# Scan preparation and scan loop in one block, and an eighth of x spread by TensorE, in a vision tower kernel

## The chip, the cores and the metric

One core of a Trainium2 chip runs the whole kernel in one launch. The metric is the device time of one execution in microseconds; the lower the better.

## What is computed

The reference takes 16 images of 3 x 96 x 96 and runs a small vision tower: patch tokens (37 per image with the class token, width 192), a selective scan, a mixture of experts, attention, and a second mixture of experts, each added to the residual. The change touches the selective scan alone. Cut to that:

```python
xz = x @ W_in                              # (16, 37, 192) @ (192, 768)
xp, z = jnp.split(xz, 2, axis=-1)          # 384 channels each
Bm, Cm = jnp.split(xp @ W_x, 2, axis=-1)   # 64 states each
dt = jax.nn.softplus(xp @ W_dt + b_dt)
A = -jnp.exp(A_log)
# per image, over its 37 tokens, for 384 channels and 64 states:
#   h = exp(dt * A) * h + (dt * x) * B ;  y = sum over the states of h * C
y = _selective_scan(xp, dt, A, Bm, Cm) + xp * D
y = y * jax.nn.silu(z)
return y @ W_out
```

All in float32; inside the kernel `dt` travels as three bfloat16 parts.

## The kernel before

Engines run programs of their own, in order, and wait on counting semaphores; the order of each program is written out by hand. TensorE is PE, VectorE DVE, ScalarE ACT, GpSimd POOL, and SyncE (SP) issues the transfers.

`build_scan_block` has two blocks, one after the other.

**The preparation** (lines 470 to 623) holds the 592 tokens (16 images of 37) in the columns and four groups of 96 channels (`KI` = 4). After the layer norm PE projects x in both token halves (L537), DVE copies it (L590), PE projects dt, B, C and z (`project`, L529). dt's softplus goes over the full width per channel group: bias (L598) and minus-absolute value (L601) on DVE, Exp (L559) and Ln (L562) on ACT, a correction term on DVE and POOL (L604, L511), the sums and the product with x on DVE (L610 to L614), and the split into three parts over ACT, POOL and DVE (L570, L514, L574, L623). ACT then takes Silu of z (L583). SP stores dt * x to DRAM as `x_rows` (L484), and the block ends when that has landed.

**The loop** (lines 669 to 869) runs 128 steps: 16 images of 8 steps. A step has 24 of 192 channels for each of two halves, so 128 partitions (2 halves of 64 states) by 24 x 37 = 888 columns. For step n of image b:

- SP stores the dt rows of an image (`bc_rows`, L673), loads them back in another order (`rows_bc`, L680), and loads x broadcast over 64 partitions for each half (`load_half`, L666): four loads of two steps per half and image. The last one leaves out the last half step: those 444 columns come as four short rows (`x_short`, L682) that PE spreads.
- PE spreads dt over the partitions into one of three pairs of PSUM banks (`spread`, L716), allowed once scan n - 3 is done. At step 2 it spreads the short x (`spread_x`, L723), at steps 1 to 4 it sums the states of the image before with C (`sums`, L737), at step 5 it turns the result (`turn_y`, L747).
- ACT takes the exponential of the spread in place (L807); at step 2 it copies C and the next B (L789, L783), after the exponential of step 3 the spread x (`copy_x`, L800), after that of step 5 the sums (`copy_y`, L794).
- POOL multiplies x by B (L834), and at step 0 gates the result of two images before with Silu (`gate_y`, L823).
- DVE scans (L857): the exponentials times the state plus POOL's product, along the columns; after scan 6 it adds the turned sums (`take_y`, L848).

At the end PE projects with `W_out` in two token halves and DVE adds to the residual (L865).

Of the kernel before, what the change touches and what calls it, by code (L numbers as in the profile page):

```python
# [5 lines left out]

# [16 lines left out]
T = N + 1  # L23
# [377 lines left out]
def build_scan_block(nc, A, sem, sb_in, bank, g):  # L401

    h, ident, over, ones, eps, V = (g[n] for n in ("h", "ident", "over", "ones", "eps", "V"))
    pair = g["pair"]
# [5 lines left out]
    HG2 = GRP // 2  # L410
    HC = HG2 * T
    C4 = STEPS // 2
    XR = 64
    CG, CT = 4, 10
    TP = CG * CT
    TILES = CT * 33
    bc_d = nc.dram_tensor("bc_rows", [B, ROWS, P, T], BF16).ap()
    x_d = nc.dram_tensor("x_rows", [B, KI, P, T], F32).ap()
    with ExitStack() as ctx:
# [6 lines left out]

# [5 lines left out]
        w_out = sb("w_out", [P, KI, D])  # L432

        s_wout = sem("wout_loaded")

        with ExitStack() as ctx2:
            sb2 = sb_in(ctx2)
            w_in = sb2("w_in", [P, K, 2 * DI])
            w_b = sb2("w_b", [P, KI, 2, NS])
            w_c = sb2("w_c", [P, KI, 2, NS])  # L440
            w_dt = sb2("w_dt", [P, KI, DI])
            xp = sb2("xp", [P, KI, TOK])
            v = sb2("v", [P, KI, TOK])
            e = sb2("e", [P, KI, TOK])
            l = sb2("l", [P, KI, TOK])
            dt = sb2("dt", [P, KI, TOK])
            dtx = l

            s_w = sem("scan_weights")
            s_sel = sem("sel_set")  # L450
            s_ae = sem("a_exp")
            s_cz = sem("c_zeroed")
            s_pj = sem("proj_done")
            s_evd = sem("proj_copied_dve")
            s_eva = sem("proj_copied_act")
            s_abs = sem("dt_abs")
            s_exp = sem("dt_exp")
            s_ln = sem("dt_ln")
            s_lo = sem("dt_low")
            s_cor = sem("dt_corr")  # L460
            s_sum = sem("dt_logsum")
            s_dt = sem("dt_ready")
            s_dtx = sem("dtx_ready")
            s_z0 = sem("dt_zeroed")
            s_xst = sem("x_stored")
            s_hi = sem("part_hi")
            s_r1 = sem("part_r1")
            s_mid = sem("part_mid")
            L = dict(g["norm"], base=LN_SCAN)
            with nc.Block() as block:  # L470
                @block.sync
                def _(sp):
                    sp.dma_start(w_in[:, :, :], A["L0_attn_W_in"].rearrange("(k p) d -> p k d", p=P)).then_inc(s_w, 16)
                    sp.dma_start(w_dt[:, :, :], A["L0_attn_W_dt"].rearrange("(k p) d -> p k d", p=P)).then_inc(s_w, 16)
                    wx = A["L0_attn_W_x"].rearrange("(k p) d -> p k d", p=P)
                    for u in range(2):
                        sp.dma_start(w_b[:, :, u, :], wx[:, :, 0:NS]).then_inc(s_w, 16)
                        sp.dma_start(w_c[:, :, u, :], wx[:, :, NS:2 * NS]).then_inc(s_w, 16)
                        sp.dma_start(a_neg[u * NS:(u + 1) * NS, :],
                                     A["L0_attn_A_log"].rearrange("(n a) -> n a", a=1)).then_inc(s_w, 16)  # L480
                    sp.dma_start(w_out[:, :, :], A["L0_attn_W_out"].rearrange("(k p) d -> p k d", p=P)).then_inc(s_wout, 16)
                    for m in range(KI):
                        sp.wait_ge(s_dtx, m + 1)
                        sp.dma_start(x_d[:, m, :, :].rearrange("b p t -> p b t"),  # L484
                                     dtx[:, m, :].rearrange("p (b t) -> p b t", t=T)).then_inc(s_xst, 16)
                    sp.wait_ge(s_xst, 16 * KI)

                @block.gpsimd
                def _(pool):
                    pool.memset(c_diag[:, :, :], 0.0).then_inc(s_cz, 1)  # L490
                    pool.memset(sel[:, :, :], 0.0).then_inc(s_sel, 1)
                    pool.memset(sel_x[:, :], 0.0).then_inc(s_sel, 1)
                    pool.wait_ge(s_sel, 2)
                    for half in range(2):
                        sv = sel_x[XR:XR + KI, half * NS:(half + 1) * NS]
                        pool.affine_select(out=sv, in_=sv, compare_op=ALU.not_equal, fill=1.0,
                                           base=-(2 * half + 1), pattern=[[0, NS]], channel_multiplier=1).then_inc(s_sel, 1)
                    n = 4
                    for part in range(3):
                        for half in range(2):  # L500
                            for g in range(2):
                                sv = sel[32 * g:32 * g + ROWS, :, half * NS:(half + 1) * NS]
                                pool.affine_select(out=sv, in_=sv, compare_op=ALU.not_equal, fill=1.0,
                                                   base=-(part * KI + 2 * half), pattern=[[-1, 2], [0, NS]],
                                                   channel_multiplier=1).then_inc(s_sel, 1)
                            n += 2
                            pool.wait_ge(s_sel, n)
                    for m in range(KI):

                        pool.wait_ge(s_lo, m + 1)  # L510
                        pool.tensor_tensor(dt[:, m, :], e[:, m, :], dt[:, m, :], ALU.subtract).then_inc(s_cor, 1)  # L511
                    for m in range(KI):
                        pool.wait_ge(s_hi, m + 1)
                        pool.tensor_tensor(v[:, m, :], dt[:, m, :], parts[:, 0, m, :], ALU.subtract).then_inc(s_r1, 1)  # L514

                @block.tensor
                def _(pe):
                    layer_norm_pe(pe, L, h, sq, over[:, :], TOK)
                    pe.wait_ge(s_w, 8 * 16)

                    def project(grp, lhs, rhs, kk, width):
                        if grp >= 4:
                            if grp - 4 <= 8:
                                pe.wait_ge(s_evd, grp - 3)
                            else:
                                pe.wait_ge(s_eva, grp - 12)
                        for p, (a, b) in enumerate(HALVES):
                            for k in range(kk):
                                mm = pe.matmul(bank(2 * (grp % 4) + p)[0:width, 0:b - a], lhs[:, k, :], rhs[:, k, a:b], start=(k == 0), stop=(k == kk - 1))  # L529
                        mm.then_inc(s_pj, 1)  # L530


                    pe.wait_ge(L["out"], L["base"] + 2)
                    for p, (a, b) in enumerate(HALVES):
                        for m in range(KI):
                            for k in range(K):
                                mm = pe.matmul(bank(2 * m + p)[0:P, 0:b - a], w_in[:, k, m * P:(m + 1) * P], xn[:, k, a:b],  # L537
                                               start=(k == 0), stop=(k == K - 1))
                            if p:
                                mm.then_inc(s_pj, 1)  # L540
                    pe.wait_ge(s_evd, KI)
                    for m in range(KI):
                        project(KI + m, w_dt[:, :, m * P:(m + 1) * P], xp, KI, P)
                    project(8, w_b[:, :, :, :].rearrange("p k u n -> p k (u n)"), xp, KI, 128)
                    project(9, w_c[:, :, :, :].rearrange("p k u n -> p k (u n)"), xp, KI, 128)
                    for m in range(KI):
                        project(10 + m, w_in[:, :, DI + m * P:DI + (m + 1) * P], xn, K, P)

                @block.scalar
                def _(act):  # L550
                    layer_norm_act(act, L, xc, sq, eps, TOK)
                    act.wait_ge(s_w, 8 * 16)
                    act.activation(a_neg[:, :], a_neg[:, :], ACT.Exp).then_inc(s_ae, 1)
                    act.wait_ge(s_ae, 1)
                    act.mul(a_neg[:, :], a_neg[:, :], -1.0).then_inc(s_ae, 1)

                    for m in range(KI):
                        act.wait_ge(s_abs, m + 1)
                        act.activation(e[:, m, :], e[:, m, :], ACT.Exp).then_inc(s_exp, 1)  # L559
                    for m in range(KI):  # L560
                        act.wait_ge(s_exp, m + 1)
                        act.activation(l[:, m, :], e[:, m, :], ACT.Ln, bias=1.0).then_inc(s_ln, 1)  # L562
# [106 lines left out]
        with nc.Block() as block:  # L669
            @block.sync  # L670
            def _(sp):
# [20 lines left out]
                for b in range(B):  # L692
# [6 lines left out]
                    if b + 2 < B:  # L699
                        store(b + 2)  # L700
# [1005 lines left out]
```

## Time and profile before

| what | us |
|---|---|
| time, median of 3 runs (782.13 to 787.94) | 786.2 |
| the profiled execution, its own time | 787.75 |
| its span, first to last instruction | 785.9 |
| scan block in it, 43.8 to 395.2 | 351.4 |
| loop in it, first scan's start to last scan's end | 263.0 |

PE's mean granted clock is 0.756 of full speed over the span. To read the rows: a line of the timeline gives start, busy time, engine, line, operation, operands, the count of merged instructions, and in brackets the idle time before with what ended it. The queue SPq issues transfers; the time of its line is that of the issue alone. Ends of matmuls are modelled, so of PE's rows the starts are the safer numbers.

### The profile page before, as it was taken

How to read it: one execution, taken by the hardware profiler on the slowest of the kernel's cores; microseconds unless marked ns; L12 is line 12 of the kernel's file. 1: busy time of each engine (PE TensorE's matmuls, PEld its weight loads, DVE VectorE, ACT ScalarE, POOL GpSimd, SP SyncE). 2: the span in 40 equal slices, each digit the busy share in tenths (PEclk: the TensorE clock that was granted, in tenths of full speed). 3: DMA queues.
4: the chain of work that ended last, by engine and by line, in shares of the span. 5: the costliest groups of instructions: out<-in, count | busy, mean ns of one | idle time of the engine just before them, and what ended most of it. 6: DMA issues, size and time to landing. Idle time of an engine off the chain costs nothing. (4 is left out here: it accounts for less than half of the span.)

```text
span 785.9 us, 12816 instructions
## 1 busy us (share of the span) xinstructions
PE 610.9 (78%) x5059; PEld 425.4 (54%) x5059; DVE 488.1 (62%) x592; ACT 335.4 (43%) x507; POOL 422.5 (54%) x316
## 2 busy tenths in 40 slices
PE   2859904678766887678845699999998888679997
PEld 1536601222222332223435689999995676369996
DVE  6235827999999999999437745444212372466432
ACT  1320436455565555555254404444411354464440
POOL 1030417999999999999254515445523021055451
PEclk9969955555565565565776759999996798769998
DMA  7040269999999999998062005220000000212300
GB/s 155 1 96 0 36 105 187 219 224 217 222 229 226 224 224 225 231 227 185 1 181 71 0 1 142 71 74 27 0 2 0 1 3 3 72 56 71 86 1 23
DMA packets 61753, 80.94 MB, mean 103 GB/s; under 512 B 35513, under 2 KB 50981, under 8 KB 61701
## 3 DMA queue, kind: packets, MB, share of 16 engines
q1 hardware_dynamic: 60624, 79.54, 45.3%
q10 hardware_dynamic: 1076, 0.68, 0.4%
q8 instruction: 36, 0.59, 0.3%
q14 instruction: 17, 0.13, 0.1%
HBM read 77.47 MB, written 2.73 MB: 102 GB/s over the span
## 5 line engine op out<-in xcount | busy, mean ns | idle before, releaser
L857 DVE TENSOR_TENSOR_SCAN hs<-PS,xs 128x888 f32<-128x888 f32 x128 | 247.4, 1989 | 28.3 <-ACT PS L807 20.2
L834 POOL TENSOR_TENSOR xs<-xs,bb 128x888 f32<-128x888 f32 x128 | 242.0, 1927 | 27.6 <-DMA xs<-x_rows 23.4
L1338 POOL TENSOR_TENSOR moe_hid_lo<-moe_hid,moe_hid_hi 128x592 fp32r<-128x592 f32 x72 | 109.2, 1543 | 121.6 <-ACT moe_hid_hi L1510 120.9
L807 ACT ACTIVATE PS<-PS,a_neg 128x864 f32<-128x864 f32 x128 | 122.0, 959 | 112.9 <-PE PS L716 112.6
L716 PE MATMUL PS<-rows_bc,sel 12*128 12x444 bf16 x256 | 65.5, 515 | 84.0 <-DVE hs L857 63.3
L737 PE MATMUL PS<-hs,c_diag 128*32 128x192 f32 x1184 | 109.6, 505 | 0.0
L1383 PE MATMUL PS<-moe_x_hi,moe_w_hi 128*128 128x296 f32 x288 | 89.8, 322 | 20.9 <-DVE moe_x_lo L1551 15.2
L1516 ACT ACTIVATE moe_hid<-PS,VB 128x592 f32<-128x592 f32 x72 | 54.4, 756 | 117.0 <-PE PS L1383 108.2
L1400 PE MATMUL PS<-moe_w_hi,moe_hid_hi 128*128 128x192 f32 (+1 forms) x360 | 100.8, 280 | 0.9 <-DVE moe_gT L1625 0.9
L1400 PE MATMUL PS<-moe_w_lo,moe_hid_hi 128*128 128x192 f32 (+1 forms) x360 | 100.6, 280 | 0.0
L1400 PE MATMUL PS<-moe_w_hi,moe_hid_lo 128*128 128x192 f32 (+1 forms) x360 | 100.3, 279 | 0.0
L716 PEld LDWEIGHTS PS<-rows_bc,sel 12*128 12x128 bf16 x256 | 13.4, 98 | 143.7 <-DVE hs L857 77.9
L1639 DVE SCALAR_TENSOR_TENSOR moe_acc<-PS,moe_gate,moe_acc 128x192 f32<-128x192 f32 (+1 forms) x70 | 26.5, 413 | 99.7 <-PE PS L1400 99.5
L1383 PE MATMUL PS<-moe_x_lo,moe_w_hi 128*128 128x296 f32 x288 | 86.7, 313 | 0.0
L737 PEld LDWEIGHTS PS<-hs,c_diag 128*32 128x32 f32 x1184 | 48.8, 157 | 58.3 <-issue 36.0
L1383 PEld LDWEIGHTS PS<-moe_x_hi,moe_w_hi 128*128 128x128 f32 x288 | 58.1, 202 | 22.9 <-issue 19.6
L1400 PEld LDWEIGHTS PS<-moe_w_hi,moe_hid_hi 128*128 128x128 f32 (+1 forms) x360 | 69.3, 192 | 1.3 <-DVE moe_gT L1625 1.2
L1400 PEld LDWEIGHTS PS<-moe_w_hi,moe_hid_lo 128*128 128x128 f32 (+1 forms) x360 | 69.3, 193 | 0.0
L1400 PEld LDWEIGHTS PS<-moe_w_lo,moe_hid_hi 128*128 128x128 f32 (+1 forms) x360 | 69.3, 193 | 0.0
L1383 PEld LDWEIGHTS PS<-moe_x_lo,moe_w_hi 128*128 128x128 f32 x288 | 57.9, 201 | 0.0
L1510 ACT CAST moe_hid_hi<-moe_hid 128x592 fp32r<-128x592 f32 x72 | 47.3, 679 | 0.0
L1383 PE MATMUL PS<-moe_x_hi,moe_w_lo 128*128 128x296 f32 x144 | 45.1, 313 | 0.0
(248 smaller groups left out, 813.6 us busy)
## 6 DMA issues: line engine op xcount, KB each, us to landing
xs<-x_rows SPq DMA_DIRECT2D x96, 444.0 KB, 7.9
xs<-x_rows SPq DMA_DIRECT2D x32, 333.0 KB, 6.8
moe_w<-in_L_ffn_w SPq DMA_DIRECT2D x8, 576.0 KB, 5.3
moe_w<-in_L_ffn_w SPq DMA_DIRECT2D x8, 384.0 KB, 3.4
moe_w<-in_L_ffn_w SPq DMA_DIRECT2D x16, 192.0 KB, 4.1
moe_w<-in_L_ffn_W SPq DMA_DIRECT2D x8, 288.0 KB, 3.2
img<-in_x SPq DMA_DIRECT2D x3, 576.0 KB, 6.7
moe_w<-in_L_ffn_W SPq DMA_DIRECT2D x8, 192.0 KB, 2.4
```

Of the source, the lines that this page charges most:

```text
L716: mm = pe.matmul(decay_ps(n)[:, g * HC:(g + 1) * HC], sel[r, c // C4, :], rows[r, b % 2, c % C4, :], start=True, stop=True)
L737: mm = pe.matmul(bank(6)[32 * q:32 * q + 32, 0:DI // 2], c_diag[:, b % 2, at:at + 32], hs[:, b % 2, :, t, :], start=(i == 0), stop=(i == C ...
L807: act.activation(d, d, ACT.Exp, scale=a_neg[:, 0:1]).then_inc(s_da, 1)
L834: pool.tensor_tensor(x, x, bb[:, b % 2, :].unsqueeze(1).to_broadcast([128, GRP, T]), ALU.mult).then_inc(s_u, 1)
L857: dve.tensor_tensor_scan(hs[:, b % 2, :, :, c].rearrange("p f t -> p (f t)"), decay_ps(n), xs[:, c, :], 0.0, ALU.mult, ALU.add).then_inc(s ...
L1338: pool.tensor_tensor(hid_p[s][1][:, m, :], hid[(s * MC + m) % 3][:, :], hid_p[s][0][:, m, :].bitcast(F32), ALU.subtract).then_inc(s_hlo, 1)
L1383: mm = pe.matmul(bank(2 * ((s * MC + m) % 2) + p)[:, 0:b - a], w, x, start=(n == 0), stop=(n == 4))
L1400: mm = pe.matmul(bank(4 + j)[0:c, (i % 2) * D:(i % 2 + 1) * D], hid_p[s][hi][:, m, i * 128:i * 128 + c], w2_p[s][wi][:, m, :], start=(n == ...
L1510: act.copy(hid_p[s][0][:, m, :], hid[(s * MC + m) % 3][:, :]).then_inc(s_hhi, 1)
L1516: act.activation(hid[(s * MC + m) % 3][:, :].rearrange("p (i f) -> p i f", i=2), pair(2 * ((s * MC + m) % 2)), gelu, bias=VB[:, bass.ds(ro ...
L1639: a = dve.scalar_tensor_tensor(acc[0:c, i, :], o, gs, acc[0:c, i, :], ALU.mult, ALU.add)
```

## The change

Both blocks become one. The weights and v, e and xp of the preparation move into the memory of the scan states, `l` into that of Silu; each piece of the preparation is one channel group of one token half (296 columns), and the second half's work is interleaved with the first's. DVE takes over POOL's two steps; ACT takes the absolute value and the sum with 1. x is stored by halves: the first half's pieces before the loop, the second's within images 2 to 5. z is projected in images 6 to 9 in eight jobs, Silu is taken once at step 2 of image 10, and the gates run in images 11 to 15, three in each. In the last step all of x (888 columns) comes as short rows; PE spreads it in two passes of 444 columns at steps 1 and 3, behind the sums, through bank 7, and ACT copies them at steps 2 and 4. The z jobs use the same bank. The core of the diff:

```diff
+    ORDER = (0, 2, 1, 3)
+    Z_FROM, SILU_AT, GATES_FROM = 6, 10 * STEPS + 2, 11
...
-                def load(b):
+                def load_rows(b):
+                    sp.wait_ge(s_wr[b % 2], 16 * (b // 2 + 1))
+                    from_one(sp, s_pdt, STEPS * (b - 1))
...
+                    n = COLS if j == STEPS // 2 - 1 else 2 * COLS
...
+                for i in range(KI):
+                    store_x(0, i)
+                store_rows(0)
                 load_x(0, 0)
+                load_rows(0)
+                for j in range(1, STEPS // 2):
+                    load_x(0, j)
+                store_rows(1)
+                for b in range(1, B):
+                    load_rows(b)
+                    if b + 1 < B:
+                        store_rows(b + 1)
+                    for j in range(STEPS // 2):
+                        sp.wait_ge(s_sc, STEPS * (b - 1) + 2 * j + 2)
+                        load_x(b, j)
+                    if 2 <= b < 2 + KI:
+                        store_x(1, b - 2)
...
                 for n in range(ALL):
                     b, c = divmod(n, STEPS)
                     if n + 1 < ALL:
                         spread(n + 1)
-                    if c == 2:
-                        spread_x(b)
                     if b >= 1 and 1 <= c < len(ROUNDS):
                         sums(b - 1, ROUNDS[c - 1], ROUNDS[c])
                     if b >= 1 and c == 5:
                         turn_y(b - 1)
+                    if c in (1, 3):
+                        spread_x(b, c // 2)
+                    if z_job(n) is not None:
+                        project_z(z_job(n))
...
+                def softplus_in(p, i):
+                    (a, b), m, piece = HALVES[p], ORDER[i], KI * p + i + 1
+                    act.wait_ge(s_v, piece)
+                    act.activation(e[:, m, a:b], v[:, m, a:b], ACT.Abs).then_inc(s_soft, 1)
+                    act.wait_ge(s_soft, soft(ABS, piece))
+                    act.activation(e[:, m, a:b], e[:, m, a:b], ACT.Exp, scale=-1.0).then_inc(s_soft, 1)
+                    act.wait_ge(s_soft, soft(EXP, piece))
+                    act.activation(l[:, m, a:b], e[:, m, a:b], ACT.Identity, bias=1.0).then_inc(s_soft, 1)
...
+                def copy_short(b, i):
+                    act.wait_ge(s_px, 2 * b + i + 1)
                     from_one(act, s_sc, STEPS * b)
+                    act.copy(xs[:, STEPS - 1, i * HC:(i + 1) * HC], bank(JOB_BANK)[:, 0:HC]).then_inc(s_xc, 1)
...
                     act.activation(d, d, ACT.Exp, scale=a_neg[:, 0:1]).then_inc(s_da, 1)
-                    if c == 3:
-                        copy_x(b)
...
+                    if c in (2, 4):
+                        copy_short(b, c // 2 - 1)
+                    if z_job(n - 1) is not None:
+                        copy_z(z_job(n - 1))
+                    if n == SILU_AT:
+                        act.wait_ge(s_z, 2 * KI)
+                        act.activation(silu[:, :, :], silu[:, :, :], ACT.Silu).then_inc(s_z, 1)
...
+                    if b >= GATES_FROM and c % 3 == 0 and gated <= b - 2:
+                        gate_y(gated)
+                        gated += 1
...
+                for i in range(KI):
+                    bias_dt(1, i)
+                    finish_dt(0, i)
+                    if i:
+                        rest_of_dt(0, i - 1)
+                        correct(1, i - 1)
+                    if i >= 2:
+                        part_lo(0, i - 2)
...
+                for i in range(KI):
+                    finish_dt(1, i)
+                    if i:
+                        rest_of_dt(1, i - 1)
+                    if i >= 2:
+                        part_lo(1, i - 2)
```

`z_job(n)` names a job at steps 5 and 7 of images 6 to 9. `finish_dt` is three DVE operations and a small memset, `rest_of_dt`, `correct`, `part_lo` and `bias_dt` one each; DVE's scans follow behind the second half's pieces, ACT's exponentials behind its casts.

## Rows read from the trace of the kernel before

**Rows 1.** By stretch: length, busy PE, PEld, DVE, ACT, POOL, clock, DMA share, GB/s
```profile
43.80:118.90 75.10, 49.92 (x222) 31.49 (x222) 35.12 (x50) 22.28 (x35) 22.44 (x27) 0.80 0.37 65
118.90:381.90 263.00, 194.44 (x1430) 71.34 (x1431) 250.36 (x158) 145.84 (x205) 245.17 (x142) 0.55 0.98 211
```

**Rows 2.** Timeline of the preparation, all engines
```profile
64.86 16.19 PE L529 MATMUL PS<-xp,w_dt 96*96 96x296 f32 x64 [0.86 <-DVE xp L590]
...
82.75 0.70 ACT L559 ACTIVATE e<-e 96x592 f32<-96x592 f32 x1 [3.29 <-DVE e L601]
83.46 1.28 ACT L562 ACT_TABLE_LOAD   x1
84.76 2.46 ACT L562 ACTIVATE l<-e 96x592 f32<-96x592 f32 x4
...
87.11 0.77 DVE L612 SCALAR_TENSOR_TENSOR dt<-v,l 96x592 f32<-96x592 f32 x1
...
103.75 2.32 ACT L583 ACTIVATE silu<-PS 96x592 f32<-96x592 f32 x4
106.32 0.30 SPq L673 DMA_DIRECT2D bc_rows<-parts  x1
...
111.95 0.45 SPq L682 DMA_DIRECT2D x_short<-x_rows  x1
...
117.31 1.29 PE L716 MATMUL PS<-rows_bc,sel 12*128 12x444 bf16 x6 [20.32 <-DMA x_short<-x_rows]
```

**Rows 3.** Timeline of VectorE in the loop
```profile
118.89 15.77 DVE L857 TENSOR_TENSOR_SCAN hs<-PS,xs 128x888 f32<-128x888 f32 x8 [15.65 <-ACT PS L807]
138.54 13.80 DVE L857 TENSOR_TENSOR_SCAN hs<-PS,xs 128x888 f32<-128x888 f32 x7 [3.88 <-POOL xs L834]
...
203.11 9.69 DVE L857 TENSOR_TENSOR_SCAN hs<-PS,xs 128x888 f32<-128x888 f32 x5
213.17 5.83 DVE L857 TENSOR_TENSOR_SCAN hs<-PS,xs 128x888 f32<-128x888 f32 x3 [0.36 <-ACT PS L807]
...
219.20 9.59 DVE L857 TENSOR_TENSOR_SCAN hs<-PS,xs 128x888 f32<-128x888 f32 x5
```

**Rows 4.** Timeline of TensorE: image 5, then the last sums at full clock
```profile
207.73 1.84 PE L723 MATMUL PS<-x_short,sel_x 4*128 4x444 f32 x2
209.50 2.15 PE L737 MATMUL PS<-hs,c_diag 128*32 128x192 f32 x24
211.58 0.55 PE L716 MATMUL PS<-rows_bc,sel 12*128 12x444 bf16 x2
...
213.50 0.55 PE L716 MATMUL PS<-rows_bc,sel 12*128 12x444 bf16 x2
213.98 1.50 PE L737 MATMUL PS<-hs,c_diag 128*32 128x192 f32 x12
...
229.51 0.85 PE L737 MATMUL PS<-hs,c_diag 128*32 128x192 f32 x12
```

**Rows 5.** Timeline of ScalarE in image 5
```profile
209.61 0.53 ACT L800 COPY xs<-PS 128x444 f32<-128x444 f32 x1 [0.34 <-PE PS L723]
212.18 0.95 ACT L807 ACTIVATE PS<-PS,a_neg 128x864 f32<-128x864 f32 x1 [2.04 <-PE PS L716]
```

**Rows 6.** By stretch, as rows 1: image 5 at half clock, then image 6
```profile
205.20:215.90 10.70, 10.70 (x86) 4.01 (x86) 10.34 (x6) 5.38 (x9) 10.70 (x6) 0.50 1.05 222
228.70:235.50 6.80, 3.39 (x34) 1.18 (x27) 6.33 (x7) 4.72 (x6) 6.67 (x4) 0.99 1.03 229
```

**Rows 7.** Groups by line: count, busy us, mean ns of one, idle before
```profile
L823 POOL TENSOR_TENSOR yT<-yT,silu 96x148 f32<-96x148 f32 x16 | 7.6, 475 | 12.1 <-DVE yT L848 12.1
...
L848 DVE TENSOR_TENSOR yT<-PS,yT 96x80 f32<-96x80 f32 x32 | 5.8, 220 | 3.8 <-PE PS L747 3.8
```

**Rows 8.** DMA issues: count, KB each, median us to landing
```profile
xs<-x_rows SPq DMA_DIRECT2D x96, 444.0 KB, 7.9
xs<-x_rows SPq DMA_DIRECT2D x32, 333.0 KB, 6.8
```

More of the change, by code:

```diff
@@ L7 @@
+import math
 from contextlib import ExitStack
@@ new lines, in build_scan_block @@
+        v, e, xp = (within_states(1, i * KI * TOK, KI, TOK) for i in range(3))
+        dt = e
+        l = silu
+        dtx = l
+        s_w = sem("scan_weights")
+        s_wout = sem("wout_loaded")
+        s_sel = sem("sel_set")
+        s_ae = sem("a_exp")
+        s_cz = sem("c_zeroed")
+        s_pj = sem("proj_done")
+        s_xp = sem("x_copied_dve")
+        s_xpa = sem("x_copied_act")
+        s_v = sem("dt_biased")
+        s_soft = sem("softplus_exp_chain")
+        s_cor = sem("dt_corr")
@@ L648, in build_scan_block, with soft, dt_chain @@
         s_po = sem("scan_out_done")
-        ALL = B * STEPS
-        ROUNDS = (0, 3, 6, 8, CT)
+        L = dict(g["norm"], base=LN_SCAN)
+        PX, PDT, PBC, PZ = 0, 2 * KI, 4 * KI, 4 * KI + 4
+        ABS, EXP, ONE = range(1, 4)
+        SUM, DT, DTX, FIRST = range(1, 5)
+        def soft(link, piece):
+            return 3 * (piece - 1) + link
+        def dt_chain(link, piece):
+            return 4 * (piece - 1) + link
         def decay_ps(n):
@@ L685, in load_x @@
                 def load_x(b, j):
[L686 to L704 removed]
+                    if b == 0:
+                        sp.wait_ge(s_xw[j // 2], 32)
@@ L706, in _, with project_x, project_dt @@
             @block.tensor
             def _(pe):
+                layer_norm_pe(pe, L, h, sq, over[:, :], TOK)
+                def project_x(p, m):
+                    a, b = HALVES[p]
+                    for k in range(K):
+                        mm = pe.matmul(half_bank(m, p)[0:P], w_in[:, k, m * P:(m + 1) * P], xn[:, k, a:b],
+                                       start=(k == 0), stop=(k == K - 1))
+                    mm.then_inc(s_pj, 1)
+                def project_dt(p, i):
+                    a, b = HALVES[p]
+                    m = ORDER[i]
+                    for k in range(KI):
+                        mm = pe.matmul(half_bank(i, p)[0:P], w_dt[:, k, m * P:(m + 1) * P], xp[:, k, a:b],
+                                       start=(k == 0), stop=(k == KI - 1))
+                    mm.then_inc(s_pj, 1)
@@ new lines, in project_bc, with project_z @@
+                def project_bc(p, which):
+                    a, b = HALVES[p]
+                    pe.wait_ge(s_v, 2 * p + which + 1)
+                    w = (w_b, w_c)[which]
+                    for k in range(KI):
+                        mm = pe.matmul(half_bank(2 * p + which, 0), w[:, k, :, :].rearrange("p u n -> p (u n)"), xp[:, k, a:b],
+                                       start=(k == 0), stop=(k == KI - 1))
+                    mm.then_inc(s_pj, 1)
+                def project_z(job):
+                    p, m = divmod(job, KI)
+                    a, b = HALVES[p]
+                    from_one(pe, s_z, job)
+                    pe.wait_ge(s_xc, 2 * (Z_FROM + job // 2 + 1))
+                    for k in range(K):
+                        mm = pe.matmul(bank(JOB_BANK)[0:P, 0:HT], w_in[:, k, DI + m * P:DI + (m + 1) * P], xn[:, k, a:b],
+                                       start=(k == 0), stop=(k == K - 1))
+                    mm.then_inc(s_pj, 1)
@@ L756, in project_out @@
                         for k in range(KI):
-                            mm = pe.matmul(bank(first_bank + m)[0:P, 0:b - a], w_out[:, k, m * P:(m + 1) * P], yT[:, k, a:b],
+                            mm = pe.matmul(bank(first + m)[0:P, 0:b - a], w_out[:, k, m * P:(m + 1) * P], yT[:, k, a:b],
                                            start=(k == 0), stop=(k == KI - 1))
                     mm.then_inc(s_po, 1)
+                pe.wait_ge(s_w, 8 * 16)
+                pe.wait_ge(L["out"], L["base"] + 2)
+                for p in range(2):
+                    for m in range(KI):
+                        project_x(p, m)
+                pe.wait_ge(s_xp, KI)
+                for i in range(KI):
+                    project_dt(0, i)
+                pe.wait_ge(s_xpa, KI)
+                for i in range(KI):
+                    project_dt(1, i)
+                for p in range(2):
+                    for which in range(2):
+                        project_bc(p, which)
+                pe.wait_ge(s_bc, 4)
+                pe.wait_ge(s_v, 2 * KI)
+                pe.wait_ge(s_sel, 16)
                 spread(0)
@@ L819, in _ @@
             def _(pool):
+                pool.memset(sel[:, :, :], 0.0).then_inc(s_sel, 1)
+                pool.memset(sel_x[:, :], 0.0).then_inc(s_sel, 1)
+                pool.wait_ge(s_sel, 2)
+                for half in range(2):
+                    sv = sel_x[XR:XR + KI, half * NS:(half + 1) * NS]
+                    pool.affine_select(out=sv, in_=sv, compare_op=ALU.not_equal, fill=1.0,
+                                       base=-(2 * half + 1), pattern=[[0, NS]], channel_multiplier=1).then_inc(s_sel, 1)
+                n = 4
+                for part in range(3):
+                    for half in range(2):
+                        for q in range(2):
+                            sv = sel[32 * q:32 * q + ROWS, :, half * NS:(half + 1) * NS]
+                            pool.affine_select(out=sv, in_=sv, compare_op=ALU.not_equal, fill=1.0,
+                                               base=-(part * KI + 2 * half), pattern=[[-1, 2], [0, NS]],
+                                               channel_multiplier=1).then_inc(s_sel, 1)
+                        n += 2
+                        pool.wait_ge(s_sel, n)
+                pool.memset(c_diag[:, :, :], 0.0).then_inc(s_cz, 1)
+                pool.memset(Cs[:, TOK:], 0.0).then_inc(s_cz, 1)
+                pool.memset(yT[:, :, TOK:], 0.0).then_inc(s_cz, 1)
                 def gate_y(b):
                     pool.wait_ge(s_yd, b + 1)
+                    pool.wait_ge(s_z, 2 * KI + 1)
                     o = yT[:, :, b * T:(b + 1) * T]
                     pool.tensor_tensor(o, o, silu[:, :, b * T:(b + 1) * T], ALU.mult).then_inc(s_gy, 1)
+                gated = 0
                 for n in range(ALL):
@@ L835, in _ @@
                                        ALU.mult).then_inc(s_u, 1)
-                    if c == 0 and b >= 2:
-                        gate_y(b - 2)
-                gate_y(B - 2)
-                gate_y(B - 1)
+                    if b >= GATES_FROM and c % 3 == 0 and gated <= b - 2:
+                        gate_y(gated)
+                        gated += 1
+                for b in range(gated, B):
+                    gate_y(b)
             @block.vector
             def _(dve):
+                layer_norm_dve(dve, L, h, xc, xn, TOK)
```

405 lines of the change are left out of this document (183 added, 222 removed).

## Prediction

> **What bounds the kernel now.** I read the profile in this order: the stretches of the scan block, the order of its preparation, the scans on VectorE, one image of the loop on TensorE and ScalarE, and the granted clock.
>
> The stretches [rows 1] part the block: preparation from 43.8 to the first scan at 118.9 (75.1 us, VectorE busy 35.1 of them), then the loop of 128 scans (263.0 us, VectorE busy 250.4, the DMA engines at 0.98). So the first is a chain with idle engines, and the second leaves little idle time on VectorE.
>
> In the preparation [rows 2] each step takes the whole width and the next waits for it. At its end Silu with its table holds ScalarE until 106.07; the block ends, and only at 106.32 are the dt rows stored. They come back with the short x rows, for which TensorE waits until 117.31. The first scan starts at 118.89.
>
> In the loop [rows 3] five scans take 9.59 us, 1.918 each, and the two adds of `take_y` delay the next scan by 0.28. An image without a wait is thus 8 x 1.918 + 0.28 = 15.62 us. The steady one takes 219.20 - 203.11 = 16.09: its scan 4 waits 0.36 to 0.47 us for an exponential. Image 1 began 3.88 us late (POOL waited for x), and its 31 scans up to 203.11 took 64.57, 16.7 an image: there the DMA set the pace.
>
> TensorE [rows 4] explains scan 4's wait. The last scan of the image before ends at 205.10. TensorE then spreads dt, sums, spreads again beside the short x (207.73), sums (209.50), and reaches the spread for step 4 only at 211.58. ScalarE starts on that 0.60 later and takes 0.95 [rows 5], so scan 4 starts at 213.17. In this image TensorE was granted 0.50, that is 1.2 GHz, while busy for 10.70 us without a gap [rows 6].
>
> **The preparation, part by part.** dt's 64 matmuls, 0.253 each [rows 2], now come as eight half pieces of 2.02 us from about 64 on: the first half is there at 66, 68, 70 and 72, the second at 80, B and C (32 matmuls) at 88. z's 32 leave this stretch. TensorE is not last in what follows.
>
> A half-width operation is not in the trace. On VectorE 592 columns take 0.77 [rows 2] and 80 take 0.22 [rows 7]; the line through both gives 0.45 for 296 (bounds: 0.385, half of the row, and 0.60). On ScalarE 592 take 0.70 and 444 take 0.53 [rows 2, 5]: I take 0.43.
>
> First half: the last piece is biased at 72.5, three ScalarE steps with their waits take 1.4, the correction ends at 74.35. Then VectorE runs in order: per piece bias 0.50, finishing 3 x 0.45 and a small memset 1.55, and rest, correction, low part 3 x 0.45, together 3.4. Four pieces are 13.6; its waits for ScalarE (1.28 of table ahead of Ln and again ahead of Exp) I put at 1.8. The first half's last low part ends at 89.8. From the store of the rows to TensorE's first matmul it was 117.31 - 106.32 = 11.0 [rows 2], by the same three trips: 100.8.
>
> Second half, on VectorE meanwhile: the D product 1.8, finishing 4 x 1.55, rest and low part 8 x 0.45, together 11.6: 101.4. ScalarE copies B (0.2), loads the Exp table (1.28) and exponentiates (0.95): the first scan starts at 103.9, **15.0 us earlier**. POOL's first product (1.9 from 101.7) lies beside it. The two paths end 0.6 apart, so a faster one alone gains no more than that. With the bounds of a half operation VectorE's two chains of 25.2 become 21.6 to 33.6: the start lies between 100 and 112, the saving between 7 and 19. c_diag's zeroing moves on POOL behind the selections, with some 50 us to spare: nothing.
>
> If the new Abs needed a table of its own, eight pieces would add up to sixteen loads, and the saving would be gone. The casts that ScalarE does between Ln and Silu caused no load, which speaks for simple functions being free of one.
>
> **The loop.** *x over DMA.* Each half's last load of 333 KB becomes 222, so 3,330 KB per image become 3,108 [rows 8], about 1 us at the loop's pace. Image 1's rows are now stored only behind image 0's x; but that x starts ahead of the loop, so I take 1.0 us of wait in place of 3.88. SP also issues four half-width x stores behind the loads of images 2 to 5; nothing needs them before image 8.
>
> *Two passes.* Each pass follows a run of sums, and ScalarE copies it in its own queue. That is the added wait, twice an image: behind `copy_short` stands the next step's exponential, and for that VectorE waits. A pass takes 1.84 us, its copy 0.53, with 0.04 between [rows 4, 5]. At 1.2 GHz, with 205.10 as zero:
> - pass 0 starts at 2.63, where the old spread started; its copy is done at 5.04 and exponential 3 at 6.0, while scan 3 was due at 5.7. These 0.3 go into the old wait of scan 4, whose spread stands at 6.48 as before.
> - pass 1 starts at 213.50 - 205.10 = 8.40; its copy is done at 10.81, exponential 5 at 11.78, scan 5 starts at 11.82. Before it was 213.17 + 1.92 - 205.10 = 9.99: **1.83 us lost per image.**
> - the last sums end at 8.40 + 1.77 + 1.50 = 11.7, y's copy at 12.4, exponential 6 at 13.4, before scan 5 ends (13.74): no further loss. An image takes 16.09 + 1.83 = 17.9.
>
> At 2.4 GHz the last sums take 0.85 instead of 1.50 [rows 4] and a pass about half, and the loss goes. The level rose in six of the ten images after 219, while TensorE summed, and fell again within 7 us ([rows 6] has the first of the six). When it rises at the second sums, pass 1 is half served: I estimate 16.9. I take half the images each way, 17.4.
>
> The Trainium skill's page "TensorE: Matmul & The Clock Gate" (Part 1) calls the lower rate the default and says that activity releases it; by it, more work on TensorE lifts the level, and the loop is that of rival 1. In this trace 10.70 us without a gap did not lift it [rows 6].
>
> *z and Silu.* Images 6 to 9 get two z jobs each, eight half-rate matmuls of 0.5 us between them: the one at step 5 holds the spread of step 7 by 2.0 us, of which 1.3 is slack: 0.7 x 4 = 2.8. Silu at image 10 puts 1.28 + 2.3 + 1.28 ahead of an exponential; pass 1's wait lies inside it, so it costs 2.9 more than another image.
>
> The Trainium skill's page "ScalarE: Activation LUTs" (What ACT_TABLE_LOAD costs) has a drain of 1.38 us with each switch, which would put the sum some 5 us higher. Here the load began 0.01 after the last Exp ended, and Ln began 0.02 behind it [rows 2]: none is seen.
>
> *Gates.* Of POOL's gating products of 0.475 [rows 7], 14 go to images 11 to 15, three in each. POOL's 245.2 us [rows 1] are 15.3 an image with one of them; two more make 16.3, below 17.4: hidden, unless the images get shorter.
>
> **The sum.** First image 15.4 + 1.0, fifteen at 17.4 = 261.0, z 2.8, Silu 2.9: 283.1 against 263.0, **20.1 us more**. With 15.0 less ahead, the profiled execution's 787.75 becomes 792.9; it stands 1.55 above the median of 786.2, which gives **791**. Later stages I leave as they are.
>
> **Rivals.**
> 1. The level rises and stays: 15 x 15.62 + 16.4 + 2.9 = 253.6, 9.4 less than now, with the 15.0: 762. For: more work on TensorE. Against: [rows 6].
> 2. Pass 1 is hidden: images stay at 16.09 and z hides too, 16.4 + 241.4 + 2.9 = 260.7, in all 17 less: 769. For: ScalarE is busy 146 of 263 us [rows 1]. Against: its queue is in order, and there the copy stands first.
> 3. Slower: the level stays low all through the loop, the sums being cut by the passes. All images at 17.9: 290.6, 27.6 more, in all 12.6: 799; if the spread can't start beside the pass, 0.8 per image more: 811. It decides as soon as pass 1 ends after scan 4 has begun.
> 4. The preparation hardly shortens (half pieces at 0.60, start at 112): 799.
>
> **Numbers.** Forecast 0.52, rivals 0.14, 0.13, 0.15 and 0.06. About 1% is what a measurement can tell here (778 to 794). The forecast alone reaches from 778 to 800: 0.02 faster, 0.40 same, 0.10 slower. Rivals 1 and 2 add 0.27 to faster; 3 and 4 add 0.18 to slower and 0.03 to same. So faster 0.29, same 0.43, slower 0.28. The range takes in rivals 1 and 2 at its low end, and 4 and 3 without its tail: 762 to 804.
>
> **What would show it.** Right: a first scan near 104; scan 5 waiting 1 to 2 us for its exponential in most images, with ScalarE held by the copy of pass 1; the loop's DMA below 0.95; one wait of some 5 us at image 10. Wrong: scans closed up to 15.6 with the level at 1.00; a first scan after 109; idle time on VectorE put down to POOL.

## The result, and the profile after

The changed kernel takes 796.6 us (median of 4 runs, 795.31 to 797.57) and the kernel before 784.2 (4 runs, 776.12 to 787.94; the prediction had three of them): ratio 1.0171 (95% interval 1.0118 to 1.0223), slower by 1.7%. The forecast of 791 is 5.6 short; the range holds the result, the likeliest class ("within 1%") does not.

The profiled execution (797.57 us, span 795.7) is 9.8 longer in span than that of before. The first scan starts 15.6 earlier (118.89 to 103.26), the loop is 23.7 longer (263.0 to 286.7), and what follows the last scan 1.7 longer. By stretch (length, busy PE, PEld, DVE, ACT, POOL, clock, DMA share, GB/s), after [rows 1]:

```profile
43.80:103.30 59.50, 43.59 (x192) 27.39 (x192) 33.37 (x82) 32.66 (x71) 9.09 (x21) 0.79 0.37 78
103.30:390.00 286.70, 224.25 (x1493) 83.27 (x1493) 252.46 (x158) 158.62 (x232) 246.34 (x142) 0.55 0.86 182
111.00:118.00 7.00, 2.20 (x8) 0.41 (x8) 7.00 (x4) 3.56 (x4) 5.22 (x3) 0.50 0.45 87
176.00:194.00 18.00, 13.25 (x112) 5.36 (x108) 15.80 (x10) 10.37 (x17) 15.22 (x9) 0.59 1.00 193
212.00:230.00 18.00, 17.37 (x102) 6.68 (x94) 15.80 (x11) 9.42 (x16) 16.31 (x10) 0.50 1.05 224
318.40:336.20 17.80, 14.35 (x98) 5.01 (x96) 15.82 (x12) 9.55 (x14) 16.41 (x12) 0.50 0.84 192
```

The loop's clock stayed at 0.55 and its DMA share fell from 0.98 to 0.86, as the forecast had it. But that share is a mean: 0.45 ahead of image 1, and in the fourth line full, at only 193 GB/s. One line further down, at 1.05, the DMA engines move 224.

VectorE's timeline, after [rows 3]:

```profile
103.26 15.29 DVE L973 TENSOR_TENSOR_SCAN hs<-PS,xs 128x888 f32<-128x888 f32 x8 [2.10 <-ACT PS L823]
124.05 7.83 DVE L973 TENSOR_TENSOR_SCAN hs<-PS,xs 128x888 f32<-128x888 f32 x4 [5.50 <-POOL xs L878]
...
194.02 7.87 DVE L973 TENSOR_TENSOR_SCAN hs<-PS,xs 128x888 f32<-128x888 f32 x4 [2.02 <-POOL xs L878]
...
292.71 7.70 DVE L973 TENSOR_TENSOR_SCAN hs<-PS,xs 128x888 f32<-128x888 f32 x4 [5.13 <-ACT PS L823]
...
318.38 7.68 DVE L973 TENSOR_TENSOR_SCAN hs<-PS,xs 128x888 f32<-128x888 f32 x4
326.29 4.14 DVE L973 TENSOR_TENSOR_SCAN hs<-PS,xs 128x888 f32<-128x888 f32 x2 [0.23 <-ACT PS L823]
332.06 3.90 DVE L973 TENSOR_TENSOR_SCAN hs<-PS,xs 128x888 f32<-128x888 f32 x2 [1.62 <-ACT PS L823]
335.88 0.36 DVE L929 TENSOR_TENSOR yT<-PS,yT 96x80 f32<-96x80 f32 x2
336.16 1.99 DVE L973 TENSOR_TENSOR_SCAN hs<-PS,xs 128x888 f32<-128x888 f32 x1
```

From scan 7 of image 11 (the first at 318.38, behind a `take_y`) to scan 7 of image 12 it is 336.16 - 318.38 = 17.78 us. The last line of the stretches shows a clock of 0.50 in it: a low-clock image. An image in which the level rises for a while takes less, as image 14 with 17.00. Scan 3 waits 0.23 (326.29) and scan 5 1.62 (332.06) for an exponential. Image 10 has Silu's wait of 5.13. What the forecast put at 1.0 in all is POOL's waits for x: 5.50 us ahead of image 1, and 1.2 to 2.0 ahead of images 4 and 5. Idle time on VectorE put down to POOL was among its signs of being wrong. SP's queue shows the first:

```profile
97.12 3.70 SPq L573 DMA_DIRECT2D xs<-x_rows  x6
100.86 0.59 SPq L549 DMA_DIRECT2D bc_rows<-parts  x1
111.18 1.65 SPq L558 DMA_DIRECT2D rows_bc<-bc_rows  x2
...
113.74 5.92 SPq L573 DMA_DIRECT2D xs<-x_rows  x8
...
141.14 0.58 SPq L544 DMA_DIRECT2D x_rows<-silu  x1
```

Image 1's rows are stored behind image 0's six loads of x, and SP waits for that store until 111.18. Image 1's own x stands behind it in the queue, though its first slots had come free some 6 us earlier. The last line is the first of the four stores of the second half's x. The DMA issues of the loop give their size and their time to landing:

```profile
xs<-x_rows SPq DMA_DIRECT2D x90, 444.0 KB, 7.6
...
x_rows<-silu SPq DMA_DIRECT2D x4, 111.0 KB, 9.7
```

TensorE in image 12, after [rows 4], and ScalarE beside it, after [rows 5]:

```profile
322.99 1.10 PE L648 MATMUL PS<-x_short,sel_x 4*128 4x444 f32 x1
...
327.32 1.50 PE L662 MATMUL PS<-hs,c_diag 128*32 128x192 f32 x14
328.76 1.10 PE L648 MATMUL PS<-x_short,sel_x 4*128 4x444 f32 x1
328.76 0.55 PE L640 MATMUL PS<-rows_bc,sel 12*128 12x444 bf16 x2
...
331.96 0.55 PE L640 MATMUL PS<-rows_bc,sel 12*128 12x444 bf16 x2
```

```profile
330.64 0.53 ACT L793 COPY xs<-PS 128x444 f32<-128x444 f32 x1 [2.24 <-PE PS L648]
331.06 0.96 ACT L823 ACTIVATE PS<-PS,a_neg 128x864 f32<-128x864 f32 x1
```

Pass 1 and the spread of step 5 are both entered at 328.76. ScalarE waits 2.24 us for the pass, copies it, and only then takes exponential 5. So the order of ScalarE's queue seemed to be the loss.

### The profile page after: what moved, and what is told of

It reads as the page before. It is cut to its first block and busy times, and to the rows that moved or that the text cites. A ratio compares the mean times of both kernels' runs of the same rounds, so it can differ in the third digit from the quotient of the medians.

```text
span 795.7 us, 13049 instructions
## 1 busy us (share of the span) xinstructions
PE 636.5 (80%) x5091; PEld 434.9 (55%) x5091; DVE 488.2 (61%) x621; ACT 358.7 (45%) x570; POOL 410.7 (52%) x310
## 5 line engine op out<-in xcount | busy, mean ns | idle before, releaser
L662 PE MATMUL PS<-hs,c_diag 128*32 128x192 f32 x1184 | 107.1, 497 | 0.0
L1499 PE MATMUL PS<-moe_x_hi,moe_w_hi 128*128 128x296 f32 x288 | 88.3, 317 | 20.8 <-DVE moe_x_lo L1667 15.6
L1755 DVE SCALAR_TENSOR_TENSOR moe_acc<-PS,moe_gate,moe_acc 128x192 f32<-128x192 f32 (+1 forms) x70 | 26.4, 413 | 99.8 <-PE PS L1516 99.6
L648 PE MATMUL PS<-x_short,sel_x 4*128 4x444 f32 x64 | 52.8, 920 | 0.0
```

What stands on the lines that cost most here:

```text
L648: pe.matmul(bank(JOB_BANK)[:, 0:HC], sel_x[XR:XR + KI, :], xr[XR:XR + KI, b % 2, i * HC:(i + 1) * HC], start=True, stop=True).then_inc(s_p ...
L662: mm = pe.matmul(bank(Y_BANK)[32 * q:32 * q + 32, 0:DI // 2], c_diag[:, b % 2, at:at + 32], hs[:, b % 2, :, t, :], start=(i == 0), stop=(i ...
L1499: mm = pe.matmul(bank(2 * ((s * MC + m) % 2) + p)[:, 0:b - a], w, x, start=(n == 0), stop=(n == 4))
L1755: a = dve.scalar_tensor_tensor(acc[0:c, i, :], o, gs, acc[0:c, i, :], ALU.mult, ALU.add)
```

## The experiments

Theory: the loop loses to the two passes at the low clock, and besides to the late rows and the four stores. Rivals: the passes are nothing and it is all DMA; or the passes cost only by ScalarE's order, or only by the clock. The table has every run; images are taken from VectorE's timeline, from one image's scan 0 to the next's. Ratios are to the kernel before on the same chip.

| kernel | first scan | loop | images 2 to 6 | 11 to 15 | ratio (interval) |
|---|---|---|---|---|---|
| before | 118.9 | 263.0 | 82.3 | 80.5 | 1 |
| changed | 103.3 | 286.7 | 90.0 | 87.4 | 1.0171 (1.0118 to 1.0223) |
| changed, another chip | 103.4 | 289.7 | 90.2 | 87.4 | 1.0098 (1.0016 to 1.0180) |
| one pass | 103.0 | 285.1 | 96.0 | 81.1 | 1.0019 (0.9982 to 1.0055) |
| two passes alone | 121.7 | 273.3 | 84.5 | 85.4 | 1.0111 (1.0071 to 1.0151) |
| copy behind | 103.1 | 289.2 | 91.9 | 85.6 | 1.0049 (0.9987 to 1.0112) |
| matmuls added | 103.1 | 290.7 | 92.0 | 88.2 | 1.0081 (1.0033 to 1.0128) |
| rows early | 104.5 | 283.4 | 90.0 | 87.6 | 1.0027 (0.9983 to 1.0071) |
| no late stores | 102.6 | 283.1 | 84.8 | 88.0 | 0.9974 (0.9935 to 1.0014) |
| one pass, no late stores | 101.8 | 268.6 | 80.2 | 80.5 | one run: 766.6 against 791.0 |
| behind the spreads | 102.3 | 285.4 | 88.9 | 86.0 | one run: 795.7 against 788.6 |
| places alone | 100.9 | 275.1 | 89.5 | 80.8 | 0.9952 (0.9868 to 1.0035) |
| all places | 103.5 | 265.9 | 81.6 | 81.1 | 0.9813 (0.9750 to 0.9876) |

**The changed kernel on another chip.**

> The changed kernel as it is, on the chip of the other runs, so that theirs have one to stand against. A ratio to before of 1.012 to 1.022 as in the first comparison, a loop of 285 to 289 us, the wait of scan 5 at 1.6 us in low-clock images.

The slowdown is there, though its lower end is near nothing; ratio and loop lie just outside what was expected. The loops of the two executions differ by 3, with images 7 and 8 at 18.5 here and 17.3 there: less than that says nothing about a loop. Images 2 to 6 differ by 0.2 and images 11 to 15 agree, so these columns carry the comparison. Of the other kernels only two stood on this chip (behind the spreads, places alone).

**One pass in the merged order.**

```diff
-                    if c in (1, 3):
-                        spread_x(b, c // 2)
+                    if c == 2:
+                        spread_x(b, 1)
```

> The changed kernel with a sixteenth of x spread by one pass at step 2 and copied behind exponential 3, as before the change; the merged preparation and loop stay. My theory (two passes lengthen each image, by the copy ahead of exponential 5 and by TensorE's own lateness): images fall to about 16.1 us, the loop from 286.7 to 266 to 270 us, the DMA share in it goes back to about 0.97, and the time is 776 to 781 us. Rival (the loss is in the merged order, the stores of the second half's x and the rows among the loads): the images in the middle of the loop stay above 17 us and the time is 790 us or more.

Both parts of it came true in different images, and neither theory had that: the late images fall to 16.1 to 16.4, but images 2 to 6 rise to 96.0, so the time, 793.1, missed the expected 776 to 781 by 12 us. Some of this is the chip's, on which the kernel before takes 791.8.

**One pass, and no late stores.**

```diff
-                    if 2 <= b < 2 + KI:
-                        store_x(1, b - 2)
...
-                        src = x_d[b, 2 * u:2 * u + 2]...
+                        src = x_d[b % HB, 2 * u:2 * u + 2]...
```

> The changed kernel with a sixteenth of x by one pass, and without the four stores of the second half's x; images 8 to 15 load x of images 0 to 7 instead, so that part of the result is left out. With one pass and the stores, images 2 to 6 took 96.1 us and the loop 285.1. If the stores' transfers are what made those images long, images 2 to 6 fall to 82 to 85 us and the loop to 270 to 274 us. If one pass leaves too many bytes for the DMA engines in the merged order anyway, images 2 to 6 stay above 90 us.

The loop falls by 16.5 and images 2 to 6 to 80.2, both a little further than expected. Images 2 to 6 by stretch, with the stores, then without:

```profile
142.40:238.40 96.00, 66.45 (x478) 24.52 (x476) 78.90 (x51) 46.36 (x67) 75.88 (x41) 0.54 0.98 192
```

```profile
141.20:221.50 80.30, 64.39 (x478) 23.83 (x478) 78.36 (x51) 46.56 (x67) 76.40 (x42) 0.56 1.04 224
```

96.0 us at 192 GB/s are 18.43 MB, 80.3 at 224 are 17.99: the 0.44 between are the four stores. At 224 GB/s the 18.43 would take 82.3 us. So by this estimate the stores cost 13.7 us beyond their bytes, 3.4 each, for 111 KB that go out in rows of 37 tokens.

**No late stores, two passes.** The same edit on the changed kernel.

> The changed kernel without the four stores of the second half's x; images 8 to 15 load x of images 0 to 7 instead, so that part of the result is left out. If these stores cost the loop time as transfers (the DMA engines moved 183 to 193 GB/s at a share of 0.94 to 1.00 in the images that hold one, against 224 in the next), the waits of images 3 to 6 for GpSimd go, images 2 to 6 fall from 90.0 to 85 to 88 us and the loop from 286.7 to 281 to 284 us. If they cost nothing, as the prediction had it: images 2 to 6 stay within 1 us of 90.0, and the loop within 2 us of 286.7.

Images 2 to 6 fall from 90.0 to 84.8, slightly below the expected 85 to 88, and the loop by 3.6 (the first two images took 1.0 longer here, the last five 0.6). The four kernels make a square for images 2 to 6: with one pass the stores add 15.9 (80.2 to 96.0), with two 5.2. Read the other way, the second pass adds 4.6 without the stores and takes off 6.0 with them. It leaves fewer bytes to load, which fits, as in these images the DMA engines decide, but bytes and places were not varied apart. In images 11 to 15, which hold no stores, it adds 6 to 8.

**Two passes alone,** in the kernel before.

> The kernel before with the two passes of x through one bank as its only change; its preparation, with both halves ahead of the loop and no stores among the loads, stays. My theory: images of 17 to 17.8 us where they were 16.1 to 16.4, a loop of 278 to 283 us against 263.0, a time of 799 to 804 us, with images 3 to 5 no longer than the others. Rival (the stores and the merged order cost the loop its time, not the passes): a loop within 4 us of 263 and a time within 1% of before.

The ratio is 1.0111; the loop grows by 10.3, less than expected, but clearly more than the rival allows. From image 4 to image 14 each takes 16.94 to 17.07, with the same waits, and the level rises once in each (a mean clock of 0.60):

```profile
273.49 7.69 DVE L857 TENSOR_TENSOR_SCAN hs<-PS,xs 128x888 f32<-128x888 f32 x4
281.40 4.14 DVE L857 TENSOR_TENSOR_SCAN hs<-PS,xs 128x888 f32<-128x888 f32 x2 [0.23 <-ACT PS L807]
286.45 3.91 DVE L857 TENSOR_TENSOR_SCAN hs<-PS,xs 128x888 f32<-128x888 f32 x2 [0.90 <-ACT PS L807]
```

**The copy behind exponential 5.**

```diff
+                    if c == 5:
+                        copy_short(b, 1)
...
-                    if c in (2, 4):
-                        copy_short(b, c // 2 - 1)
+                    if c == 2:
+                        copy_short(b, 0)
```

> The changed kernel with the copy of the second pass moved from ahead of exponential 5 to behind it in ScalarE's queue; nothing else changes. If ScalarE's queue order is the whole of the loss, the wait of scan 5 (1.62 us) goes, low-clock images take about 16.1 us where they took 17.8, and the time falls by 13 to 20 us. If TensorE is late itself, since the second pass stands ahead of the spread of step 6, the wait moves to scan 6 at 1.0 to 1.4 us, low-clock images stay above 17.2 us, and the time falls by 3 to 8 us. If neither decides, nothing changes.

Scan 5 still waits:

```profile
312.77 4.14 DVE L975 TENSOR_TENSOR_SCAN hs<-PS,xs 128x888 f32<-128x888 f32 x2 [0.23 <-ACT PS L823]
318.15 3.90 DVE L975 TENSOR_TENSOR_SCAN hs<-PS,xs 128x888 f32<-128x888 f32 x2 [1.23 <-ACT PS L823]
```

```profile
315.25 0.55 PE L640 MATMUL PS<-rows_bc,sel 12*128 12x444 bf16 x2
316.14 0.94 PE L648 MATMUL PS<-x_short,sel_x 4*128 4x444 f32 x1
```

```profile
317.17 0.95 ACT L823 ACTIVATE PS<-PS,a_neg 128x864 f32<-128x864 f32 x1 [2.29 <-PE PS L640]
```

Of 1.62 us ScalarE's order is 0.39; low images take 17.39, 0.39 less. The spread for step 5 is shown at 315.25, beside the first part of the pass; its exponential starts only at 317.17, just behind the second part (316.14 + 0.94 = 317.08), where it otherwise follows a spread by 0.6. So the spread was released only behind the pass. The wait stayed at scan 5: neither theory had that. The loop as a whole, 289.2, was no shorter.

**Each pass behind the spread of its step.**

```diff
+                    if c in (2, 4):
+                        spread_x(b, c // 2 - 1)
```

> The changed kernel with each pass one step later and right behind the spread there, ahead of the sums (steps 2 and 4), its copy at steps 3 and 5. If it was only the order of the second pass and spread 5 on TensorE that made scan 5 late: its wait goes, low-clock images take 16.0 to 16.5 us where they took 17.8, the loop 268 to 274 us. If TensorE at the low clock has too much work between the start of an image and spread 6, whatever its order: scan 5's wait falls but scan 6 waits 1 us or more for exponential 6, and low-clock images stay above 17.0 us.

```profile
327.70 3.92 DVE L973 TENSOR_TENSOR_SCAN hs<-PS,xs 128x888 f32<-128x888 f32 x2 [0.47 <-ACT PS L823]
333.26 2.01 DVE L973 TENSOR_TENSOR_SCAN hs<-PS,xs 128x888 f32<-128x888 f32 x1 [1.63 <-ACT PS L823]
```

```profile
331.25 0.55 PE L640 MATMUL PS<-rows_bc,sel 12*128 12x444 bf16 x2
```

```profile
332.26 2.81 ACT L823 ACTIVATE PS<-PS,a_neg 128x864 f32<-128x864 f32 x3
```

The wait moves whole, to scan 6, and low images take 17.8 again, as the second theory had it. The spread of step 6 stands at 331.25, behind all the sums and both passes. Exponential 6, which takes 0.95, could start 0.6 later, at 331.85, and starts at 332.26, behind two copies: again some 0.4 is ScalarE's order. The other 1.2 is TensorE's: it has too much to do, at the low level, from an image's start to the spread of step 6, in either order.

**Matmuls added to hold the clock up,** at steps 5, 6, 7 and 0; their result is never read.

> The changed kernel with one matmul of 96 by 444 columns more at steps 5, 6, 7 and 0 of the images without a z projection; its result is never read, so this adds work and takes none away. If the low granted clock is what makes the passes dear, and more work on TensorE in its idle stretch holds the clock up: a clock of 0.9 or more in the loop, images of 15.4 to 15.9 us, a loop of 260 to 268 us, a time of 772 to 780 us. If the clock does not stay up with that work, each added matmul runs at the low clock for about 1.5 us in stretches where TensorE was idle for 2 to 6 us: images of 17.8 us or more and a time of 797 to 810 us.

```profile
305.60:393.00 87.40, 83.30 (x518) 28.19 (x518) 77.89 (x51) 46.68 (x68) 76.63 (x52) 0.66 0.75 163
```

TensorE is busy for 83.3 of 87.4 us, and the clock is 0.66, where the changed kernel has 0.54 in these images. They follow the level: 16.3 to 17.0 us at 0.70 to 0.71 in images 11 to 13, 20.2 at 0.50 in image 14. The loop is no shorter, and the time, 801.8, is that of the second theory. As the clock never reached the 0.9 of the first one, what the passes cost at full clock stays unmeasured.

**Rows of image 1 early.**

```diff
                 store_rows(0)
+                store_rows(1)
                 load_x(0, 0)
```

> The changed kernel with the rows of image 1 stored right behind those of image 0, ahead of image 0's loads of x in SP's queue; nothing else changes. My theory now: image 1 waits 5.5 us since its loads of x stand in SP's queue behind that store, and the DMA engines stand idle for it (share 0.45 from 111 to 118 us). Then image 1's wait falls to 1 to 2 us, and the loop from 286.7 to 279 to 283 us. Rival (the DMA engines bound the first seven images anyway, so what is gained at image 1 is waited for in images 2 to 6): image 1's wait falls, images 2 to 6 take longer than the 90.0 us of the changed kernel, and the loop stays at 285 us or more.

Image 1's wait goes altogether, and image 1 starts at 119.87 in place of 124.05. But the first scan starts 1.2 later, and image 1 itself now takes 17.8 (15.9 before, probably because TensorE and ScalarE had run ahead during the wait). At the loop's end 2.1 us are left. The loop, 283.4, is just above the expected 279 to 283. Nothing was given back in images 2 to 6, which take 90.0 in both, so the rival is out.

**The places of the passes alone:** pass 0 into step 7 of the image before, pass 1 to step 2 ahead of the sums, z at steps 5 and 6.

```diff
+                    if c == 2:
+                        spread_x(b, 1)
...
-                    if c in (1, 3):
-                        spread_x(b, c // 2)
+                    if c == STEPS - 1 and b + 1 < B:
+                        spread_x(b + 1, 0)
```

> Only the places of the two passes move, as in the version with all places changed: the first into the last step of the image before, the second to step 2 ahead of the sums, the z projections to steps 5 and 6. Rows and stores stay as in the changed kernel. If places are what the passes cost: plain images from the seventh on take 16.05 to 16.4 us, and the loop falls by 8 to 12 us to 275 to 279; the rest of the 20.8 us that the version with all three gained is the rows' and the stores'. If the early rows and the spread stores made most of that gain: a loop above 282 us.

The loop falls by 11.6 to 275.1, as expected; images 11 to 15 take 16.06 to 16.31. Images 2 to 6 stay at 89.5, with the four stores still among their loads.

**All places:** this with the rows early and the second half's x in 16 small stores.

```diff
-                    if 2 <= b < 2 + KI:
-                        store_x(1, b - 2)
+                        if 2 <= b < HB and j >= 1 and late:
+                            store_pair(*late.pop(0))
```

> The changed kernel with the first pass of each image issued in the last step of the image before, and copied at step 1; the second at step 2 ahead of the sums, and copied at step 3; the z projections at steps 5 and 6; the rows of image 1 stored early; and the second half's x stored in 16 parts of two images, two or three to an image, from image 2 to 7. If each cost found so far is one of place (the second copy ahead of exponential 5, the late rows, four stores in a bunch), images take 16.0 to 16.4 us, with at most 4 us of waits for x in the first seven, the loop 263 to 270 us, and the time is 1.5 to 2.5% below that of the kernel before. Rival (TensorE has no room for a second pass at the low clock wherever it stands): images of 17 us and more, a loop of 277 us or more, and no gain on the kernel before.

Faster than before by 1.9%, with the loop at 265.9, both as expected. An image without z or Silu:

```profile
286.32 9.59 DVE L984 TENSOR_TENSOR_SCAN hs<-PS,xs 128x888 f32<-128x888 f32 x5
296.38 5.83 DVE L984 TENSOR_TENSOR_SCAN hs<-PS,xs 128x888 f32<-128x888 f32 x3 [0.47 <-ACT PS L834]
302.13 0.36 DVE L940 TENSOR_TENSOR yT<-PS,yT 96x80 f32<-96x80 f32 x2
302.41 9.59 DVE L984 TENSOR_TENSOR_SCAN hs<-PS,xs 128x888 f32<-128x888 f32 x5
```

```profile
288.00:304.00 16.00, 14.19 (x96) 5.12 (x96) 15.53 (x11) 9.75 (x14) 13.53 (x10) 0.50 0.85 184
```

16.09 us with both passes, at a clock of 0.50. Of the 9.2 us more than with the places alone, images 0 and 1 have 5.4 and images 2 to 6 have 7.9; images 7 to 10 give 3.7 back. As its first scan is 2.6 later, 6.6 are left at the loop's end. The early rows alone had left images 2 to 6 at 90.0, so there it is the stores' new places that count; in images 0 and 1 no store stands, so there it is the rows.

## Why the prediction was right and wrong

**Preparation: right.** 15.0 forecast, 15.6 measured; short x rows, VectorE and the first scan at 99.6, 101.2 and 103.3 against 100.8, 101.4 and 103.9. Abs and Identity needed no table load; the loads stand where the forecast had them, between Exp and Ln. The gain of the merge is real, and the loop loses more than that.

**The two passes: the size right, the reason wrong.** The forecast had 17.9 for low images and 16.9 for those with a rise; they take 17.8 and 17.0 to 17.1. z's wait ahead of scan 7 is 0.4 to 0.6 us where 0.7 was forecast, and image 10 takes 20.7 where 20.3 was. The step that failed is the wait: the forecast laid 1.83 us to ScalarE's queue, in which the copy stands ahead of exponential 5, and took the spread entered beside the pass as done beside it. The order is worth 0.39 us. The rest is TensorE's time: the spread comes free only behind the pass, and with the order turned the wait goes on to scan 6. That the size was right is luck, as both readings put exponential 5 behind the pass. The sign "ScalarE held by the copy of pass 1" came true and could not tell them apart. So rival 2 (the pass hidden) was dismissed for a wrong reason: its images of 16.09 come, where no z is projected, once one pass stands in TensorE's idle step and the other earlier.

**Image 1's wait: mis-sized.** 1.0 forecast, 5.50 measured: the step counted that image 0's x starts ahead of the loop, but not what stands behind the waiting row store in SP's queue. The first image with that wait took 20.8 in place of 16.4.

**The late stores: a term costed at nothing.** "Nothing needs them before image 8" looked at who waits for the stores, not at what they take from the loads of x. They lengthen images 2 to 6 by 5.2 us, and by 15.9 where one pass leaves the DMA engines more to load.

**How it adds up.** Against the forecast loop of 283.1: the first image +4.4; images 2 to 6 +2.3 (90.0 for 87.7, in which the stores' 5.2 meet images that were 2.9 shorter without them); image 1 -1.5 (15.9, right behind its wait); images 7 to 9 -2.4 (17.3 each, as the level rose in all three, where half was assumed); the rest +0.8. That is 286.7. The two missed terms come to 9.6 us, and images shorter than forecast cover 6.8 of them: that the sum came within 4 us is in part luck. With 0.6 more saved ahead of the loop and 1.7 lost behind it, left as it was in the forecast, 5.1 us more became 9.8 in the profiled executions, 1.2%. The medians are 12.4 apart, 1.7%: the kernel before was profiled 3.6 above its median, the changed one 1.0, so 2.6 of it is scatter.

**The rivals.** Rival 1 (the level up and staying) did not come, also not with matmuls added: there the clock was 0.66 with TensorE busy nearly throughout, against 0.54 without them. The page "TensorE: Matmul & The Clock Gate" of the Trainium skill (Part 1) has activity release the lower rate; the trace with the added matmuls bears that out in part only, as the level rose for some of the time and fell again in spite of the work. Rival 3 (level low all through, 799) is nearest in time, yet images with a rise were there. Rival 4 gives 799 as well, but the first scan came at 103.3 and not at 112. After the change, too, a load of a table stands within 0.02 us of the operations on either side of it:

```profile
78.70 0.43 ACT L739 ACTIVATE hs<-hs 96x296 f32<-96x296 f32 x1
79.15 1.28 ACT L741 ACT_TABLE_LOAD   x1
80.44 0.45 ACT L741 ACTIVATE hs<-hs 96x296 f32<-96x296 f32 x1
```

The Trainium skill's page "ScalarE: Activation LUTs" (What ACT_TABLE_LOAD costs) has a drain of 1.38 us with each switch; this trace shows none here.

**Open.** Why the level rises in some images only; what two passes cost at a clock that stays up; which of the two passes' moves gained how much, as both moved together; why the stores move so slowly (the size of their rows was not varied); and most of the 1.7 us after the last scan (0.6 of them lie in the first output projection, 7.06 us in place of 6.38).

## What to carry to other kernels

A transfer that nobody waits for still takes from those that somebody waits for: price moved stores by what the DMA engines do where they land, and read GB/s beside the share. When an engine is late, turn the order and see whether the wait goes or only moves; if it moves, take work out of that stretch. Two halves of a change can each hide the other's price, so test them apart and together.

## What was not expected of the hardware

Full DMA engines moved 224 GB/s in images 2 to 6 without the four late stores and 192 with these 111 KB each among the loads. A spread of dt shown at the same time as a pass of x (315.25, in the kernel with the copy behind) was released only behind it. The level rose once in each image of 17.06 us in the kernel with two passes alone, and stayed at 0.50 through images of 16.09 us with the same two passes elsewhere.
